# Attention loops of five engines written out instead of run as hardware loops

### What is the reference?

```
B, L, D, H = 4, 2048, 256, 16        # 16 channels per head
mod = (silu(c) @ wmod)               # sa, ca, ga, sb, cb, gb
h = layernorm(x) * (1 + ca) + sa
k, v, q = split(h @ w_in.T)
logits = q @ k.T / sqrt(16) + bias[h, i - j]
x = x + ga * (softmax(logits) @ v)
h = layernorm(x) * (1 + cb) + sb
x = x + gb * fp4_ffn(h)
```

### What was edited?

On each of the five engines the hardware loops of the attention become loops of the generating program, so that all 256 steps stand in the instruction stream one after the other, and every wait names a constant. The sync engine keeps its order of heads, and the order of the work on every engine is as before. In the kernel before, the first and the last pair stood outside the loops already.

```diff
 # sync engine
-                    with sp.Fori(1, H - 1) as h:
+                    for h in range(1, H - 1):
                         head(h, False, False)
 # TensorE (HP = 2 pairs per head, H = 16)
-                    def pairs(first, end, hs):
-                        with pe.Fori(first, end) as np_:
-                            pair(np_, "middle", hs)
-
-                    pair(0, "first", 0)
-                    pairs(1, HP, 0)
-                    with pe.Fori(HP, HP * (H - 1), 2 * HP) as of_head:
-                        pairs(of_head, of_head + HP, 1)
-                        pairs(of_head + HP, of_head + 2 * HP, 0)
-                    pairs(HP * (H - 1), HP * H - 1, 1)
-                    pair(HP * H - 1, "last", 1)
+                    for np_ in range(HP * H):
+                        pair(np_, np_ // HP % 2)
 # ScalarE
-                    pair(0, "first")
-                    with act.Fori(1, N // 2 - 1) as np_:
-                        pair(np_, "middle")
-                    pair(N // 2 - 1, "last")
+                    for np_ in range(N // 2):
+                        pair(np_)
 # VectorE
-                    with dve.Fori(HP, HP * (H - 1), 2 * HP) as of_head:
-                        for k, hs in ((0, 1), (HP, 0)):
-                            pairs(of_head + k, of_head + k + HP - 1, hs)
-                            pair(of_head + k + HP - 1, "crossing", hs)
...
+                    for np_ in range(HP * H):
+                        pair(np_, np_ // HP % 2)
 # GpSimd
-                    with pool.Fori(1, H - 1) as h:
-                        item(h, 0, False, False, False, behind)
-                        item(h, 1, True, False, False, same)
-                        with pool.Fori(2, B) as b:
-                            item(h, b, False, False, False, same)
...
+                    for i in range(STEPS):
+                        h, c = i // (B * NC), i % NC
+                        if 0 < i < STEPS - 1:
+                            row_shift(i + 1, 0 if i == 1 else entry(i - 2, POS_SHIFT), (c + 1) % 2)
+                        if i >= LEAD + 1:
+                            finish(i - LEAD - 1)
+                        if i >= LEAD:
+                            group_sums(i - LEAD, c % 2)
+                        if i // NC % B == 1 and h < H - 1:
+
+                            load_tables(pool, h + 1, c)
```

More of the change, by code:

```diff
@@ L866, in step, with pair @@
                                     shift_rows(i + 1, (c + 1) % 2, bank_of(POS_SHIFT))
-                    def pair(np_, kind, hs):
+                    def pair(np_, hs):
                         for u in range(2):
@@ L873, in pair @@
                                 i = n * NC + c
-                                more = not (kind == "last" and i >= STEPS - LEAD)
+                                more = i < STEPS - LEAD
                                 pe.wait_ge(s_shrow[c % 2], 16 * SHIFT_DMAS * (n * (NC // 2) + c // 2 + 2))
@@ L939, in copy_shift, with pair @@
                         nc.scalar.copy(shiftT[:, pr, :], p_log[0:SHIFT_ROWS * TPC, bank, 0:P // 2].bitcast(fp16)).then_inc(s_shT, 1)
-                    def pair(np_, kind):
+                    def pair(np_):
                         for u in range(2):
@@ L1016, in pair @@
                                 i = n * NC + c
-                                next_head = kind == "crossing" and u + (c + LEAD) // NC == 2
+                                next_head = np_ % HP == HP - 1 and np_ < HP * H - 1 and u + (c + LEAD) // NC == 2
                                 ms = 1 - hs if next_head else hs
@@ L1020, in pair @@
                                     dve.wait_ge(s_tab, TAB_COUNT * (np_ // HP + 2))
-                                step(i, c, ms, not (kind == "last" and i >= STEPS - LEAD))
+                                step(i, c, ms, i < STEPS - LEAD)
                     dve.sem_inc(s_row, START)
@@ L1074, in group_sums, with finish @@
                         nc.gpsimd.tensor_tensor(o_sum[:], o_two[:, :, 0, :], o_two[:, :, 1, :], ALU.add).then_inc(s_osum, 1)
-                    def finish(i, h, b, c):
+                    def finish(i):
+                        h, b, c = i // (B * NC), i // NC % B, i % NC
                         pool.wait_ge(s_den, i + 1)
@@ L1082, in finish @@
                         pool.wait_ge(s_norm, i + 1)
-                        gate = mod_ga[:, bass.ds(b, 1), bass.ds(h * HD, HD)].broadcast_to((P, TPC, HD))
+                        gate = mod_ga[:, b:b + 1, h * HD:(h + 1) * HD].broadcast_to((P, TPC, HD))
                         nc.gpsimd.tensor_tensor(o_g[:], o_n[:], gate, ALU.mult).then_inc(s_xg, 1)
                         pool.wait_ge(s_xg, i + 1)
-                        rows = X[:, bass.ds(b * NT + c * TPC, TPC), bass.ds(h * HD, HD)]
+                        rows = X[:, b * NT + c * TPC:b * NT + (c + 1) * TPC, h * HD:(h + 1) * HD]
                         nc.gpsimd.tensor_tensor(rows, rows, o_g[:], ALU.add).then_inc(s_xup, 1)
@@ L1095, in _ @@
                     row_shift(1, None, 1)
[L1097 to L1127, removed]
-                    with pool.Fori(2, B) as b:
-                        item(0, b, False, False, False, same)
@@ L1142, in _ @@
                             group_sums(i, i % 2)
-                        finish(i, H - 1, B - 1, NC - LEAD - 1 + k)
+                        finish(i)
         with ExitStack() as st:
```

### What does the profiler show before the change?

How to read it: one execution, slowest core, us unless ns; L and a number is a source line. 1 busy time by engine, 2 the same in 40 slices (tenths; PEclk the granted TensorE clock), 3 DMA queues, 4 the chain that set the end, 5 groups by cost and what they waited for, 6 DMA issues and landing times. The chain is left out here.

```text
span 5065.2 us, 174119 instructions
## 1 busy us (share of the span) xinstructions
PE 4137.7 (82%) x61952; PEld 1685.3 (33%) x61952; DVE 3418.0 (67%) x6184; ACT 2881.8 (57%) x5540; POOL 1023.9 (20%) x2509
## 2 busy tenths in 40 slices
PE   2495788888888888888888888888888888588888
PEld 1362222222222222222222322232222222355555
DVE  7435566666666666666666766676666665789888
ACT  1253566666666666666666666666666666233332
POOL 0001111111111111111111111111111111355554
PEclk6697999999999999999999999999999999799999
DMA  2243101010111111110101010111111100000000
GB/s 88 89 160 95 41 17 42 18 45 22 40 25 36 30 30 36 24 43 22 43 18 42 17 42 18 41 28 39 24 35 30 30 17 10 35 11 12 11 12 14
DMA packets 235834, 180.99 MB, mean 36 GB/s; under 512 B 164705, under 2 KB 217825, under 8 KB 232673
## 3 DMA queue, kind: packets, MB, share of 16 engines
q1 hardware_dynamic: 226418, 118.78, 8.8%
q0 software_dynamic: 6144, 49.16, 4.2%
q10 hardware_dynamic: 2544, 2.76, 0.2%
HBM read 124.92 MB, written 44.64 MB: 33 GB/s over the span
## 5 line engine op out<-in xcount | busy, mean ns | idle before, releaser
L983 DVE CUSTOM_DVE_ANT_0 half_out<-p_max,sum_tab 128x1024 bf16<-128x1024 f32 x2048 | 2501.2, 1224 | 1302.3 <-PE p_max L769 1265.4
L921 ACT ACTIVATE probs<-p_log 128x512 f32<-128x512 f32 x4096 | 2224.7, 595 | 1210.8 <-PE p_log L789 1095.8
L780 PE MATMUL p_log<-q_st,k_st 50*32 50x512 f16 x16384 | 1359.6, 391 | 505.6 <-PEq L757 437.3
L789 PE MATMUL p_log<-bias_tab,pick 64*32 64x512 f16 x16384 | 1129.2, 389 | 23.7 <-issue 22.3
L769 PE MATMUL p_max<-k_st,q_st 48*32 48x512 f16 x16384 | 1085.1, 388 | 73.7 <-DMA k_st<-k_scr 35.1
L799 PE MATMUL p_acc<-probs,v_st 128*32 128x512 f32 x8192 | 1128.7, 620 | 3.8 <-issue 3.3
L780 PEld LDWEIGHTS p_log<-q_st,k_st 50*32 50x32 f16 x16384 | 408.5, 90 | 1776.9 <-issue 1680.9
L1057 POOL TENSOR_SCALAR neg_max<-row_max 128x4 f32<-128x4 f32 x256 | 56.0, 219 | 2142.3 <-DVE row_max L992 2142.3
L769 PEld LDWEIGHTS p_max<-k_st,q_st 48*32 48x32 f16 x16384 | 339.5, 93 | 264.0 <-issue 141.2
L1320 PE MATMUL p_gu<-wguT,xqT 128*128 128x352 f32 x1024 | 347.1, 496 | 3.4 <-ACT xqT L1243 3.4
L799 PEld LDWEIGHTS p_acc<-probs,v_st 128*32 128x32 f32 x8192 | 164.8, 108 | 418.1 <-issue 418.1
(11 more groups left out here) (142 smaller groups left out, 3028.8 us busy)
## 6 DMA issues: line engine op xcount, KB each, us to landing
sum_tab<-g_sum_scr POOLq DMA_DIRECT2D x64, 496.0 KB, 4.9
q_st<-q_scr SPq DMA_DIRECT2D x384, 64.0 KB, 2.1
k_st<-k_scr SPq DMA_DIRECT2D x384, 64.0 KB, 2.1
q_st<-shiftT SPq DMA_DIRECT2D x1024, 1.0 KB
bias_tab<-g_scr POOLq DMA_DIRECT2D x64, 254.0 KB, 5.3
q_scr<-part SPq DMA_DIRECT2D x32, 384.0 KB, 2.4
k_scr<-part SPq DMA_DIRECT2D x32, 384.0 KB, 2.7
X<-in_L_attn_x SPq DMA_DIRECT2D x16, 512.0 KB, 9.0
```

The costliest lines, as they stand in the source:

```text
L780: nc.tensor.matmul(p_log[g * COLS:(g + 1) * COLS, bank_of(POS_LOG[kt]), :], k_st[r * ROWS:r * ROWS + rows, u, at:at + COLS], q_st[r * ROWS ...
L789: last = nc.tensor.matmul(p_log[g * COLS:(g + 1) * COLS, bank_of(POS_LOG[kt]), :], pick[r * ROWS:(r + 1) * ROWS, :], bias_tab[r * ROWS:(r ...
L921: nc.scalar.activation(probs[:, kt, :], p_log[:, bank_of(POS_LOG[kt]), :], ACT.Exp).then_inc(s_bank, 1)
L983: nc.vector.tensor_tensor_reduce(out=half_out[:, hf, :], in0=p_max[:, hf, :], in1=sum_tab[:, hs, at:at + HW], scale=1.0, scalar=-3.0e38, o ...
```

### What were the times without the change?

| | |
|---|---|
| median of 3 runs | 5067.43 us (5065.45 to 5081.51) |
| the profiled execution's own time | 5066.95 us |
| its span | 5065.2 us, 174119 instructions |
| TensorE matmuls (PE) busy | 4137.7 us, 82% |
| VectorE (DVE) busy | 3418.0 us, 67% |
| ScalarE (ACT) busy | 2881.8 us, 57% |
| GpSimd (POOL) busy | 1023.9 us, 20% |
| mean granted TensorE clock | 0.945 of full speed |
| instruction queues q8 and q14 | 8.67 MB and 1.63 MB |

### What was expected?

The prediction took TensorE, together with its partners, to bound the attention. Saving 105 us of jumps and perhaps 10 us of register arithmetic, it expected 4950 us, between 4890 and 5020 us, with 0.86 for faster by over 0.3%.

### What happened to the run time?

The kernel now needs 1.7% more time.

The kernel written out takes 5157.21 us (5149.69 to 5165.04, 4 runs) against 5066.44 us (4 runs) for the kernel before: ratio 1.0172, 95% interval 1.0148 to 1.0197. It is slower by 1.7%, although it runs fewer instructions and fetches less code.

A forecast was written before the change was run, and what follows sets the result against it.

The forecast's parts named there:

- Jumps: TensorE's attention loops: written out, 14 inner and 6 outer jumps go, saving 80 + 25 = 105 us.
- Register arithmetic: Ahead of waits in the attention: it goes as well, saving perhaps 10 us, since most waits are reached early.
- straight code passed a pair's edge without loss: TensorE between loops: two steps take 28.54 us without a jump, 34.28 across an inner one, so the jump costs.
- Fetching: TensorE's instruction queue: 8.67 MB seems fetched every turn already, so a straight stream should ask for little more.
- The other engines: Their loops in the attention: their jumps lie in slack, since a pair edge without a TensorE jump shows none.
- The way to lose: Other engines' new fetches meet table loads, starving TensorE: 0.8 us more per step, about 5165 us; slower: chance 0.08.

### Why was the prediction wrong?

The prediction was 4950 us; measured were 5157 us. The main cause: the change took the register operations out of TensorE's stream, and with waits on constants alone its code arrives later. That code comes in transfers of 16 KB, pages of 256 instructions, and TensorE can stall where one page ends and the next is not there yet. The transfers started 63 instead of 83 instructions ahead of a page's end (medians), and the stall there rose from 0.37 to 0.79 us, over 224 of the 256 steps from 160.2 to 334.1 us. With seven of TensorE's waits in a step put back on registers (a move sets the register ahead of each), and all else written out, the transfers started 82 ahead, the stalls fell to 174.6 us, and the kernel took 0.9781 of the time before instead of 1.0172. That is about 3.9% of the time before, or some 200 us; in the two profiled executions, from different runs, the 224 steps differ by 139.7 us (3434.9 and 3295.2) and the page ends by 159.5 us. The mean granted clock in the attention was a little higher with register waits, 0.99 against 0.98 of full speed; what that gave was not separated.

Point by point:

- Jumps. The forecast was that 20 jumps of TensorE cost 105 us. The jumps are real: the trace before shows 74.6 us behind them, 3 to 5 us each. The forecast priced all 14 inner jumps at 5.7 us from one row; in the trace those of one inner loop cost about 5 us and those of the other about 3. With the two inner loops alone written out, and register waits kept, the kernel gained 1.4% (70.9 us, where the forecast gives 80). So the mechanism was right and its price somewhat high.
- Register arithmetic. The forecast counted the end of the register arithmetic ahead of waits as a gain of some 10 us, with no row behind it. This is the step that failed, in sign and in size: taking it away added 173.9 us at page ends, more than the 74.6 us that the jumps gave back. That straight code passed a pair's edge without loss was true, but that code still had its register operations.
- Fetching. The forecast said that a straight stream asks for little more code, and so put its cost at nothing. It asks for less, 8.08 MB instead of 8.67 MB. The volume wasn't the question; the moment at which each transfer starts was.
- The other engines. The forecast said that their jumps lie in slack, and put nothing on writing them out. With those four alone written out the kernel took 1.0057 of the time before, a small loss of their own.
- The way to lose. It named about 5165 us, close to what came, but that is luck: its mechanism was the other engines' new fetches meeting table loads and starving TensorE. Those four written out alone took 1.0057 of the time before, TensorE alone 1.0171. With the table loads taken away the written-out kernel was still 57 us slower than the looped one without them.

The sum over the 224 steps: page ends 334.1 - 160.2 = +173.9 us, jumps -74.6 us, the median step 224 x (13.91 - 13.77) = +31 us, and -44 us for all that is left, which was not taken apart (28.8 to -15.3); together +86 us, and 3434.9 - 3348.5 is +86.4 us. The rise of the median step comes with the other four engines' written-out streams, since it is there without TensorE's and missing with TensorE's alone. What in them does it was not looked for.

The Trainium skill, page "Runtime: NRT & Kernel Launch", section "Instruction fetch mechanics", says that code is fetched ahead in 16 KiB blocks of 256 instructions, and that crossing into the next block is mostly hidden. The size agrees with the trace (8.08 MB in 493 transfers). The hiding came only where a transfer started early, with 0.12 us left of the stall at 2.5 to 3 us ahead; in all, page ends cost 334.1 us in 224 steps here. The same section of the Trainium skill says that a taken branch breaks the fetching ahead and that full unrolling is therefore preferred. The first agrees with the 74.6 us behind jumps; unrolling made this kernel slower until register waits were back, and the measurement decides.

### What carries over to other kernels?

When an engine runs a long stream of short instructions (here about 486 in a step of some 14 us), look at the "issue" idle time inside groups of equal instructions, and count at which instruction it falls: a fixed distance, here 256, points to code that comes late, whatever the fetch volume is. Try the parts of an unrolling one at a time: fewer jumps gained here, constant waits on TensorE lost, and the best of the kernels measured had no jumps and register waits. A prediction should not book fewer instructions as a gain without a row that shows an engine waiting for them.

### What did the runs show of the hardware that was not expected?

- A register move ahead of seven TensorE waits per step moved the start of its page transfers from 63 to 82 instructions ahead of the page end (medians of 425 and 431 page ends). Why is open. Whether the move, the wait's comparison with a register, or just any further instruction in that place does it was not told apart, and loops with constant waits were not tried.
- In the trace with register waits, page ends with more of these moves among the 256 instructions before them had earlier transfers: medians of about 77 and 78 instructions ahead with two and three moves, 90 with four (172 page ends), 114 with five (17). This agrees with the moves as the cause and does not show it by itself, since the place in the step goes with their number.
- The effect doesn't need a jump: in the looped kernel's first turn of its first loop that repeats, with no jump yet in the attention, the transfers already start 84 instructions ahead, and in its two pairs of loops that run once, without register operations ahead of waits, 57 and 60.
- Moving a loop's code by 64 or 192 instructions changed the time by -0.18% and +0.68%, and hardly what its page ends cost.
